# The token list of a mixture-of-experts stage: indirect stores to DRAM, or one-hot matmuls on chip with the projections beside the routing

### What is the reference?

```
xn  = layernorm(x)
out = x + attention(xn) + experts(xn)

attention: qkv = xn @ c_attn_w + c_attn_b; 16 heads of 16; causal softmax(q k^T / 4);
           in heads 0, 1, 2 the weights are multiplied by 1.6 in one region of the
           keys' positions and normalized again; then @ v, @ c_proj_w + c_proj_b
experts:   probs = softmax(xn @ router_w.T); each token takes its 2 best of 8 experts, gates normalized
  for k in (0, 1):
    pos  = number of earlier tokens with the same expert; keep = pos < 1280
    y    = gelu(xn[token] @ w1[e]) @ w2[e]           # for the tokens of each expert
    out += gate * keep * y
```

### Which lines change?

The list no longer goes through DRAM. VectorE splits each slot into its block and its lane, and makes from them, eight columns of tokens at a time, a one-hot over the 128 lanes and two rows over the 71 blocks (the token's number in two summands, its place in the column and the column's first token). TensorE sums their products in one PSUM bank, which becomes `tokens`. The subtraction for the low halves goes from VectorE to GpSimd. The first chunk's projections run ahead of the counts of the routing, the other chunks beside it; the list parts stand four each between chunks 5 and 6 and behind chunk 7. The staging buffers of units 2 and 3 move to another tile.

```diff
 gpsimd, stage queries:
-    scatter(0, 0, first=True)
-    scatter(0, 1, first=True)
-    with pool.Fori(1, NT // GROUP // 2) as i:
-        scatter(i, 0)
-        scatter(i, 1)
...
+    with pool.Fori(0, NCH) as i:
+        for fc, q, r in units:
+            pool.wait_ge(s1_ready[q], START + 2 * i + r + 1)
+            pool.tensor_tensor(s_st[fc][:, 1, :], t_st[q][:], s_st[fc][:, 0, :], ALU.subtract).then_inc(s2_ready[q], 1)
 scalar:
-    act.wait_ge(gap_ready, START + 1)
-    act.activation(e2[:], e2[:], ACT.Exp).then_inc(e2_ready, 1)
-    act.wait_ge(routed, START + 1)
-    with act.Fori(0, NCH) as i:
+    def split(i):
         for fc, q, r in units:
             ...
+    act.wait_ge(route, START + SCALE_LINKS + 2)
+    split(0)
+    act.wait_ge(gap_ready, START + 1)
+    act.activation(e2[:], e2[:], ACT.Exp).then_inc(e2_ready, 1)
+    with act.Fori(1, NCH) as i:
+        split(i)
 vector, behind the routing:
+    link(dve.tensor_copy(block_i[:], pos[:]))
+    link(dve.tensor_scalar(block_i[:], block_i[:], 7, None, ALU.logical_shift_right))
+    link(dve.tensor_copy(block_f[:], block_i[:]))
+    link(dve.scalar_tensor_tensor(out=pos[:], in0=block_f[:], scalar=-float(P), in1=pos[:], op0=ALU.mult, op1=ALU.add))
...
+    for m in range(LIST_PARTS):                 # 8 parts of LIST_COLS = 8 columns
+        k, b0 = divmod(m * LIST_COLS, NT)
+        cols = slice(b0, b0 + LIST_COLS)
+        offset, lane = at_block[:, m % 2, 0], at_block[:, m % 2, 1]
+        SL, SB = [P, LIST_COLS, P], [P, LIST_COLS, NB]
+        if m >= 2:
+            dve.wait_ge(list_taken, START + m - 1)
+        dve.tensor_tensor(lane_now[m % 2], wide(con("lane").unsqueeze(1), SL), wide(pos[:, k, cols].unsqueeze(2), SL), ALU.is_equal)
+        link(dve.tensor_tensor(lane, wide(con("block").unsqueeze(1), SB), wide(block_f[:, k, cols].unsqueeze(2), SB), ALU.is_equal))
+        link(dve.tensor_tensor(offset, lane, wide(con("grid")[:, cols].unsqueeze(2), SB), ALU.mult))
+        dve.tensor_scalar(lane, lane, con("tok")[:, 0:1], None, ALU.mult).then_inc(list_ready, 1)
...
-    with dve.Fori(0, NCH) as i:
-        for fc, q, r in units:
-            dve.wait_ge(s1_ready[q], START + 2 * i + r + 1)
-            dve.tensor_tensor(s_st[fc][:, 1, :], t_st[q][:], s_st[fc][:, 0, :], ALU.subtract).then_inc(s2_ready[q], 1)
+    dve.wait_ge(listed, START + 1)
+    dve.tensor_copy(tokens[:], psB[:, 0:NB])
 tensor:
+    def list_part(n):
+        pe.wait_ge(list_ready, START + n + 1)
+        for b in range(LIST_COLS):
+            for o in (0, 1):
+                first, last = n == b == o == 0, (n, b, o) == (LIST_PARTS - 1, LIST_COLS - 1, 1)
+                ins = pe.matmul(psB[:, 0:NB], lane_now[n % 2][:, b, :], at_block[:, n % 2, o, b, :], start=first, stop=last)
+        ins.then_inc(listed if n == LIST_PARTS - 1 else list_taken, 1)
     norms()
-    count()
-    with pe.Fori(0, NCH) as i:
+    project(0)
+    count()
+    with pe.Fori(1, NCH - 2) as i:
+        project(i)
+    for n in range(LIST_PARTS // 2):
+        list_part(n)
+    project(NCH - 2)
+    project(NCH - 1)
+    for n in range(LIST_PARTS // 2, LIST_PARTS):
+        list_part(n)
 stage experts:
-    sp.dma_start(listed_rows[:], list_dram.rearrange("(b p) o -> b (p o)", p=P)).then_inc(list_loaded, 16)
-    pe.wait_ge(list_loaded, START + 16)
-    pe.transpose(psX[:, 0:NB], listed_rows[:], ident[0:NB, 0:NB]).then_inc(list_turned, 1)
-    dve.wait_ge(list_turned, START + 1)
-    dve.tensor_copy(tokens[:], psX[:, 0:NB]).then_inc(tokens_ready, 1)
```

More of the change, by code:

```diff
@@ L98, in const_layout @@
     at, cols = {}, 0
-    for name, width in (("ident", P), ("tri", P), ("mult", 3 * NT), ("eid", E), ("grid", JG),
-                        ("block", NB), ("tok", NT), ("scan", TOPK * E * NT)):
+    for name, width in (("ident", P), ("tri", P), ("mult", 3 * NT), ("eid", E), ("grid", NT),
+                        ("block", NB), ("tok", NT), ("scan", TOPK * E * NT), ("lane", P)):
         at[name] = (cols, width)
@@ L122, in const_array @@
     put("eid", np.arange(E) - E)
-    put("grid", P * np.arange(JG))
+    put("grid", P * np.arange(NT))
+    put("lane", r)
     put("block", np.arange(NB))
@@ L173, in build @@
         qk_dram = nc.dram_tensor("qk_scratch", [2, PARTS, D, S], F16, kind="Internal").ap()
-        list_dram = nc.dram_tensor("list_scratch", [NB * P, 1], F32, kind="Internal").ap()
         y_dram = nc.dram_tensor("y_scratch", [NB * P, D], F32, kind="Internal").ap()
@@ L203, in build @@
         gates = sb("gates", [P, TOPK, NT])
-        slot_out = sb("slot_out", [P, TOPK, NT], I32)
         slot_in = sb("slot_in", [P, TOPK, NT], I32)
         expert_of = sb("expert_of", [P, NB], I32)
+        tokens = sb("tokens", [P, NB], I32)
         passed = {name: sem(f"passed_{name}") for name in ("sp", "pool", "dve", "act")}
@@ L440, in stage_queries @@
                 inc = work[:, 2].rearrange("p (k e b) -> p k e b", k=TOPK, e=E)
-                late_parts = work[:].bitcast(F16).rearrange("p a x -> p (a x)")[:, 0:2 * PARTS * CH].rearrange("p (u c s) -> p u c s", u=2, c=PARTS)
+                late_parts = r_both[:].bitcast(F16).rearrange("p (u c s) -> p u c s", u=2, c=PARTS)
                 s_st = [sb(f"s_st{u}", [P, PARTS, CH], F16, scope=scope)[:] for u in range(2)] + [late_parts[:, u] for u in range(2)]
@@ L453, in stage_queries @@
                 base = sb("base", [P, TOPK, E], scope=scope)
-                blk = r_both[:, 0:NB * E].rearrange("p (b e) -> p b e", e=E)
+                blk = work[:].rearrange("p a x -> p (a x)")[:, 0:NB * E].rearrange("p (b e) -> p b e", e=E)
                 eidf = sb("eidf", [P, NB], scope=scope)
[L457 to L460, removed]
+                LIST_COLS = 8
+                LIST_PARTS = TOPK * NT // LIST_COLS
+                block_i = sb("block_i", [P, TOPK, NT], I32, scope=scope)
+                block_f = sb("block_f", [P, TOPK, NT], scope=scope)
+                lane_now = [onehot[:].bitcast(F16).rearrange("p k b e -> p (k b e)").rearrange("p (b l) -> p b l", l=P),
+                            sb("lane_now1", [P, LIST_COLS, P], F16, scope=scope)[:]]
+                at_block = work[:].bitcast(F16).rearrange("p a x -> p (a x)")[:, 0:2 * 2 * LIST_COLS * NB].rearrange(
+                    "p (j o b n) -> p j o b n", j=2, o=2, b=LIST_COLS)
                 psQ = [scope.enter_context(nc.psum_tensor(f"psQ{q}", [P, CH], F32)) for q in range(2)]
@@ L469, in stage_queries @@
                 ONEHOT_LINKS = 11
-                slots_ready, zero_ready, listed = sem("slots_ready"), sem("zero_ready"), pool_dma_sems("listed")
-                idx_ready, route, routed = sem("idx_ready"), sem("route"), sem("routed")
-                list_zeroed = sem("list_zeroed")
+                route, list_ready, list_taken, listed = sem("route"), sem("list_ready"), sem("list_taken"), sem("listed")
                 units = [(fc, fc % 2, fc // 2) for fc in range(4)]
@@ L479, in _ @@
                         sp.dma_start(w2_sb[:, e], w2_dram[e]).then_inc(w2_loaded, 16)
-                    sp.wait_ge(zero_ready, START + 1)
-                    sp.dma_start(list_dram.rearrange("(b p) o -> b (p o)", p=P), zero[:]).then_inc(list_zeroed, 16)
                     with sp.Fori(0, NCH // 2) as m:
@@ L498, in _ @@
                     start_counts(pool)
[L499 to L517, removed]
-                    scatter(0, 0, first=True)
-                    scatter(0, 1, first=True)
-                    with pool.Fori(1, NT // GROUP // 2) as i:
-                        scatter(i, 0)
-                        scatter(i, 1)
-                    for j in (0, 1):
-                        pool.wait_ge(listed[j], 16 * TOPK * NT // 2)
+                    with pool.Fori(0, NCH) as i:
+                        for fc, q, r in units:
+                            pool.wait_ge(s1_ready[q], START + 2 * i + r + 1)
+                            pool.tensor_tensor(s_st[fc][:, 1, :], t_st[q][:], s_st[fc][:, 0, :], ALU.subtract).then_inc(s2_ready[q], 1)
                 @block.scalar
                 def _(act):
-                    act.wait_ge(gap_ready, START + 1)
-                    act.activation(e2[:], e2[:], ACT.Exp).then_inc(e2_ready, 1)
-                    act.wait_ge(routed, START + 1)
-                    with act.Fori(0, NCH) as i:
+                    def split(i):
                         for fc, q, r in units:
@@ L614, in _ @@
                     link(dve.tensor_tensor(tmp.rearrange("p k b e -> p (k b e)")[:, 0:E * JG].rearrange("p (e j) -> p e j", e=E),
-                                           wide(nsum[:].unsqueeze(2), [P, E, JG]), wide(con("grid").unsqueeze(1), [P, E, JG]), ALU.is_gt))
+                                           wide(nsum[:].unsqueeze(2), [P, E, JG]), wide(con("grid")[:, 0:JG].unsqueeze(1), [P, E, JG]), ALU.is_gt))
                     link(dve.tensor_reduce(nblk[:], tmp.rearrange("p k b e -> p (k b e)")[:, 0:E * JG].rearrange("p (e j) -> p e j", e=E),
@@ L630, in _ @@
```

(27 more changed lines are left out.)

### Where does the old version spend its time?

How to read it: one execution, slowest core, us unless ns; L and a number is a source line. 1 busy time by engine, 2 the same in 40 slices (tenths; PEclk the granted TensorE clock), 3 DMA queues, 4 the chain that set the end, 5 groups by cost and what they waited for, 6 DMA issues and landing times. The chain is left out here.

```text
span 2374.0 us, 54252 instructions
## 1 busy us (share of the span) xinstructions
PE 2097.7 (88%) x15763; PEld 1096.1 (46%) x15764; DVE 1557.3 (66%) x2893; ACT 1323.2 (56%) x2547; POOL 571.2 (24%) x746
## 2 busy tenths in 40 slices
PE   6574999999993999989989999889899999999985
PEld 5224999999993233333333333333333333333324
DVE  7521222222220998988988989889889898898703
ACT  1241111111110077877877878778778778787880
POOL 1372222222223001130220321311312213114121
PEclk9787999999996589999999999999999999999998
DMA  9593111111111002222221221222211212212244
GB/s 327 106 134 63 36 35 35 38 38 35 35 35 41 28 17 60 53 64 63 46 71 51 60 69 42 70 59 54 64 63 45 68 58 57 66 44 71 49 161 118
DMA packets 106228, 156.24 MB, mean 66 GB/s; under 512 B 20600, under 2 KB 60086, under 8 KB 105734
## 3 DMA queue, kind: packets, MB, share of 16 engines
q1 hardware_dynamic: 82758, 113.47, 16.4%
q0 software_dynamic: 18656, 35.31, 7.5%
q10 hardware_dynamic: 4576, 4.47, 0.5%
HBM read 92.70 MB, written 73.34 MB: 70 GB/s over the span
## 5 line engine op out<-in xcount | busy, mean ns | idle before, releaser
L1129 DVE TENSOR_REDUCE mxp<-psM 128x1 f32<-128x512 f32 (+2 forms) x2304 | 1311.0, 638 | 187.5 <-PE psM L1242 106.1
L1205 ACT ACTIVATE probs<-psS 128x512 f32<-128x512 f32 (+1 forms) x2192 | 1119.1, 598 | 375.9 <-PE psS L1275 351.1
L1275 PE MATMUL psS<-qa,ka 50*128 50x512 f16 (+3 forms) x2304 | 684.2, 373 | 83.6 <-ACT probs L1205 58.2
L1255 PE MATMUL psM<-ka,qa 48*128 48x512 f16 (+2 forms) x2304 | 681.8, 380 | 72.9 <-DMA ka<-qk_scratch 36.3
L1297 PE MATMUL psO<-probs,vh 128*32 128x512 f32 (+2 forms) x5056 | 594.3, 550 | 0.7 <-ACT probs L1205 0.7
L1275 PEld LDWEIGHTS psS<-qa,ka 50*128 50x128 f16 x2304 | 175.1, 94 | 539.4 <-ACT probs L1205 474.4
L1255 PEld LDWEIGHTS psM<-ka,qa 48*128 48x128 f16 x2304 | 190.5, 94 | 334.8 <-DVE mxp L1129 251.2
L823 PEld LDWEIGHTS psH<-xgT,w_now 128*128 128x128 f32 x2272 | 266.6, 193 | 3.6
L823 PE MATMUL psH<-xgT,w_now 128*128 128x128 f32 x2272 | 266.9, 276 | 0.0
L760 DVE COPY xgT<-psX 128x256 f32<-128x256 f32 x71 | 30.2, 425 | 351.1 <-PE psX L811 351.1
L1108 POOL COPY vh<-v_all 128x544 f32 x14 | 9.4, 669 | 800.5 <-PE psO L1297 800.5
(11 more groups left out here) (142 smaller groups left out, 1194.4 us busy)
## 6 DMA issues: line engine op xcount, KB each, us to landing
o_scratch<-oT SPq DMA_DIRECT2D x128, 256.0 KB, 3.9
w_sb<-w SPq DMA_DIRECT2D x16, 1024.0 KB, 9.7
o_scratch<-o_scratch POOLq DMA_DIRECT2D x45, 256.0 KB, 4.1
y_scratch<-wv SPq DMA_DIRECT2D x71, 128.0 KB, 1.7
qa<-qk_scratch SPq DMA_DIRECT2D x116, 64.0 KB
ka<-qk_scratch SPq DMA_DIRECT2D x116, 64.0 KB
w_sb<-x SPq DMA_DIRECT2D x8, 512.0 KB, 6.1
xn_scratch<-w_sb ACTq DMA_DIRECT2D x8, 512.0 KB, 7.2
```

What stands on the lines that cost most here:

```text
L1129: dve.tensor_reduce(mxp[:, i, c:c + 1], psM[:, slot, 0:tile_width(tile)], AX, ALU.max).then_inc(m_done, 1)
L1205: act.activation(probs[u % 2][:, m, 0:w], psS[:, n % RING, 0:w], ACT.Exp).then_inc(exp_done, 1)
L1255: ins = pe.matmul(psM[:, slot, 0:w], qa[jg][rows, i * P:(i + 1) * P], ka[jg][rows, c * CH:c * CH + w], start=True, stop=not diagonal, tile ...
L1275: ins = pe.matmul(out_at[:, col:col + w], ka[j][rows, kb * P:(kb + 1) * P], qa[j][rows, (qt + 1) * CH - w:(qt + 1) * CH], start=True, stop ...
```

### What were the times without the change?

| | before |
|---|---|
| median of 3 runs | 2381.37 us |
| profiled execution | 2375.79 us, span 2374.0 us |
| mean granted TensorE clock | 0.942 |
| TensorE matmul busy | 2097.7 us (88%) |
| VectorE busy | 1557.3 us (66%) |
| ScalarE busy | 1323.2 us (56%) |
| GpSimd busy | 571.2 us (24%) |

### What was predicted before the run?

Stores of `qk_scratch` were taken to bound the stage: from 75 us, 72 us plus 10 for `w2` loads, ending near 160 to 165 us, 40 us earlier, 43 with the read-back. Forecast 2338 us, range 2314 to 2353 us.

### Faster or slower?

The kernel now needs 2.4% less time.

| | before | after |
|---|---|---|
| median | 2381.35 us (2379.58 to 2385.98, 4 runs) | 2322.37 us (2320.77 to 2325.49, 4 runs) |
| ratio, 95% interval | | 0.9758 (0.9739 to 0.9777) |
| span of the profiled execution | 2374.0 us | 2318.9 us |
| copy of the first block's token indices begins | 207.71 us | 152.63 us |
| first score matmul of the attention | 834.3 us | 779.4 us |

The change is faster by 59 us between the medians. The profile finds 55.1 us, and all of it ahead of the experts: the first index copy comes 55.08 us earlier, the attention 54.9 us. The other 4 us lie in which executions were profiled: that of the kernel before took 2375.79 us, 5.6 us less than its median, that of the kernel after 2320.77 us, 1.6 us less.

What follows compares the result with a forecast made beforehand.

Steps and rivals of the forecast that it cites:

- I take most of this slowness for the stores' own: In the projection stage, stores of `qk_scratch` are slow for themselves: 8.4 MB at 116 GB/s takes 72 us.
- The slice that it trusted: DMA slice near 192 us, where no scatter is issued any more; stores run at 116 GB/s there.
- 64 scatters from the DMA queues: The list's 64 indirect stores, counted as removed from the DMA queues; no separate time given.
- The start of the projections ahead of the routing, 22 us: Query and key projections can begin at about 72 us instead of behind the routing, removing about 22 us.
- The one-hots fit beside the projections, except perhaps the last two parts, some 3 us: VectorE's one-hots for the list hide beside the projections, except perhaps the last two parts, some 3 us.
- GpSimd's subtraction, 1.45 us estimated: A 512-element subtraction on GpSimd takes 1.45 us, below the 3.4 us a projection unit took before.
- the forecast's way to a slower kernel: GpSimd subtractions over 4.3 us beside busy VectorE, 32 in series ending after 207 us; about 2390 us; chance of slower 0.03.
- The 3.5 us for the read-back: Read-back, transpose and copy of the list, 203.95 to 207.71 us, leave the path: about 3.5 us.

### Why was the prediction right about the time and wrong about what filled it?

The prediction was 2338 us, in a range of 2314 to 2353 us, by a gain of 43 us; measured were 2322.37 us and 59 us. The direction and the range held, but the sum held by two errors of opposite sign: without the list parts the new kernel copies its first indices 71.3 us earlier than before, where the forecast had 43 us for the whole, and the parts then take 16.2 us of that back. That the time fell into the range is in part luck.

**The main cause.** The list's 64 indirect stores held the stage up, by two chains that ended close together. GpSimd needed 94 us to issue them (first at 94.19 us, last over at 187.9 us), and the 4-byte numbers that they wrote slowed the stores of `qk_scratch` beside them. In the timeline before:

```profile
94.19 1.23 POOL L515 DMA_INDIRECT list_scratch<-stok,sidx  x1 [1.01 <-issue]
...
186.50 1.44 POOL L515 DMA_INDIRECT list_scratch<-stok,sidx  x1 [0.30 <-issue]
```

The kernel before with these indirect stores alone left out took 2333.81 us where the unchanged one took 2385.58 us, a ratio of 0.9779 (0.9738 to 0.982), and copied its first indices at 159.78 us instead of 207.71 us: 47.9 us, where the whole change brings 55.1 us.

**"I take most of this slowness for the stores' own": the step that failed.** The prediction took the stores of `qk_scratch` to be slow for themselves. It saw stores at about 100 GB/s beside the indirect ones and 116 GB/s in one slice after the last of them, and reckoned 72 us for 8.4 MB plus 10 us for loads. After the change a store of 256 KB lands in 2.2 us at the median, ScalarE waits 1.8 us for stores in all instead of 50.1 us, and TensorE sets the pace with 1.73 us for a unit. The slice that it trusted lay too close: with only half of the indirect stores the queues kept moving 19 to 80 GB/s in most slices for 5.3 us after the last issue was over, and only then recovered; the slice of the prediction began 2.3 us after that moment, when the last indirect stores were probably still under way (with half of them issued, one took 9.6 us to land at the median).

**"64 scatters from the DMA queues": one of their two costs.** The prediction counted the indirect stores as a load on the queues and never priced the issuing itself. When the 64 transfers were issued with all indices out of bounds, so that no number reached the list, the stores of `qk_scratch` were over near 152 us, and the stage waited on for GpSimd: first indices at 199.68 us, only 8.0 us better than before. Indirect loads of single numbers in their place gave 200.65 us. So whoever had cured only the slow stores would have gained 8 us; whoever takes both chains away gains 48 us. With half of the indirect stores the copy came at 183.78 us, between the two.

**The start of the projections ahead of the routing, 22 us: about right.** They began 20.5 us earlier. With the projections put back behind the routing in the new kernel the first indices came at 172.50 us, 19.9 us later than at 152.63 us.

**"The one-hots fit beside the projections, except perhaps the last two parts, some 3 us": mis-sized.** Without the eight parts the new kernel copied its first indices at 136.43 us, so they cost 16.2 us. Between chunks 5 and 6 TensorE stopped projecting for 10.8 us, from 115.4 to 126.18 us. There VectorE was late: it had one part ready, waited for no buffer, and TensorE waited for each of the other three (2.2, 3.2 and 1.8 us). One reason is that the routing was over 10.3 us later than in the new kernel with the projections put back behind it (106.8 against 96.4 us), as VectorE's operations took 9.9 us longer beside GpSimd's subtractions. An earlier VectorE would have helped little, though. It may prepare only two parts ahead and then needs a buffer back: with the projections put back it had stood idle for 32.2 us with both buffers full, and the same stop still took 9.3 us. Behind chunk 7 the buffers were the limit in the new kernel too: VectorE stood idle for 11.0 us, and TensorE then waited 3.9 and 1.8 us for the last two parts.

**GpSimd's subtraction, 1.45 us estimated: a little too high.** It took 1.15 us undisturbed and 1.26 us on average, well under TensorE's 1.73 us for a unit; the forecast's way to a slower kernel, over 4.3 us for each beside a busy VectorE, was far off. It was VectorE that grew slower beside GpSimd, and this the prediction did not have.

So the terms: without indirect stores 207.71 becomes 159.78 us; the list on chip in place of the read-back, still with a late start and with the subtraction on GpSimd, makes it 172.50 us; the early start brings 152.63 us. The price put on the stores made the forecast gain too small, and the price put on the list parts made it too large. The 3.5 us for the read-back was not measured by itself.

### What carries over to other kernels?

When a stage has a slow transfer and a slow issuer side by side, removing one can show little: here curing the stores gave 8 us and taking away both gave 48 us, so look where each chain ends before pricing either. Do not read a transfer's own speed from a slice right behind the disturbance. Work that is put "beside" another engine's stream hides only if it is ready when its turn comes, and at most as far as its buffers reach: of four list parts in a group at most two were ready here, and TensorE stopped for the others.

### What was not expected of the hardware?

Written 4-byte numbers are dear beyond their bytes. In the kernel with half of the indirect stores, their queue took 2.9% of the DMA engines' time from 95 to 143 us, yet a 256 KB store took 10.9 us to land instead of the 2.2 us without indirect stores, and an indirect store itself 9.6 us. With all 64 issued and no number written to the list, one of them took 2.1 us, and an indirect load 3.1 us. The queue of the half (packets, MB, share):

```profile
q0 software_dynamic: 975, 0.02, 2.9%
```

That small writes in particular are the trouble fits a sentence of the Trainium skill (DMA: Bandwidth & Descriptors, Specifications), by which a transfer under 512 bytes is done as a read-modify-write. The runs show the slowing, not its inner mechanism, and none writes the same list in larger pieces.

VectorE's short operations became longer beside GpSimd's subtraction. The same operation before and after, in the groups of VectorE from 60 to 110 us of the kernel before and of the one after:

```profile
L623 DVE TENSOR_SCALAR keep<-pos 128x64 f32<-128x64 f32 x1 | 0.2, 195 | 0.0
...
L613 DVE TENSOR_TENSOR nsum<-tot 128x8 f32<-128x8 f32 x1 | 0.2, 166 | 0.0
```

```profile
L606 DVE TENSOR_SCALAR keep<-pos 128x64 f32<-128x64 f32 x1 | 1.1, 1103 | 0.0
...
L596 DVE TENSOR_TENSOR nsum<-tot 128x8 f32<-128x8 f32 x1 | 1.1, 1054 | 0.0
```

From 0.17 or 0.20 us to 1.1 us, about the length of one subtraction on GpSimd (1.15 us). The Trainium skill (GPSIMD Engine Reference, Key points) says that the two engines share their interfaces to SBUF and contend when VectorE reads two inputs or works in a two-port mode; the trace agrees in that these operations stretched while a subtraction ran, and in the kernel after with its late start, where nothing runs on GpSimd during the routing, `keep` took 0.20 us again. Over the whole routing it adds up: the same operations, from 68 us to the writing of `expert_of`, kept VectorE busy for 31.0 us in the kernel after and for 21.1 us in the one with its late start.
